# First attention layer: the last eight x2 tiles are projected behind the last sums, SyncE's order of stores changes, and x2 has seven buffers

**Trace summary.** How to read it: one execution, slowest core, us unless ns; L and a number is a source line. 1 busy time by engine, 2 the same in 40 slices (tenths; PEclk the granted TensorE clock), 3 DMA queues, 4 the chain that set the end, 5 groups by cost and what they waited for, 6 DMA issues and landing times. The chain is left out here.

```text
span 997.2 us, 14851 instructions
## 1 busy us (share of the span) xinstructions
PE 795.7 (80%) x4576; PEld 522.4 (52%) x4576; DVE 702.3 (70%) x2265; ACT 341.5 (34%) x952; POOL 429.7 (43%) x434
## 2 busy tenths in 40 slices
PE   6979999999999999436678879975656777868871
PEld 5835555555555545125566657763435555644751
DVE  4688788878888872428788889972456578872783
ACT  0513424324334233200112213232534456641573
POOL 1410000000000017776777777707777777700155
PEclk9999999999999999757898999995788799997897
DMA  9676787877876123456789889934358976625022
GB/s 293 74 74 108 127 125 142 126 118 125 134 131 119 61 77 103 127 172 201 226 251 279 267 283 291 320 124 135 102 155 173 202 197 181 195 64 167 17 82 72
DMA packets 82244, 155.15 MB, mean 156 GB/s; under 512 B 17394, under 2 KB 46068, under 8 KB 82161
## 3 DMA queue, kind: packets, MB, share of 16 engines
q0 software_dynamic: 31120, 95.06, 45.7%
q1 hardware_dynamic: 51040, 59.10, 17.4%
HBM read 184.24 MB, written 34.73 MB: 220 GB/s over the span
## 5 line engine op out<-in xcount | busy, mean ns | idle before, releaser
L500 PE MATMUL ps<-s_region,s_adj 128*128 128x512 f16 x1024 | 243.0, 381 | 0.0
L1197 POOL DMA_INDIRECT s_region<-x,s_region x143 | 151.9, 1062 | 68.3 <-issue 42.4
L500 PEld LDWEIGHTS ps<-s_region,s_adj 128*128 128x128 fp8e4 x1024 | 98.1, 98 | 114.4 <-issue 19.3
L1197 POOL DMA_INDIRECT s_region<-rows,s_region x133 | 133.2, 1002 | 45.4 <-issue 41.5
L293 POOL DMA_DIRECT2D s_adj<-in_adj_tiles x32 | 17.2, 539 | 260.7 <-PE ps L427 230.7
L1558 PE MATMUL ps<-s_region,s_cf 128*128 128x256 f32 x350 | 95.3, 428 | 40.9 <-ACT s_region L1591 40.7
L1621 DVE CUSTOM_DVE_ANT_0 ps<-s_region 128x256 f32<-128x256 f32 x175 | 69.0, 458 | 52.4 <-DMA s_region<-x,s_region 40.4
L1558 PEld LDWEIGHTS ps<-s_region,s_cf 128*128 128x128 f32 x350 | 71.2, 214 | 62.7 <-ACT s_region L1591 49.6
L1591 ACT ACTIVATE s_region<-s_region 128x256 f32<-128x256 f32 x175 | 73.3, 495 | 1.0
L1800 POOL DMA_INDIRECT out_x<-s_region x32 | 31.1, 972 | 87.0 <-ACT s_region L1894 85.2
L1287 PE MATMUL ps<-s_region,s_cf 128*128 128x256 f32 x266 | 68.6, 412 | 0.0
(11 more groups left out here) (260 smaller groups left out, 1598.0 us busy)
## 6 DMA issues: line engine op xcount, KB each, us to landing
s_adj<-in_adj_tiles POOLq DMA_DIRECT2D x38, 512.0 KB, 8.9
rows<-s_region SPq DMA_DIRECT2D x32, 264.0 KB, 2.5
s_region<-in_xx SPq DMA_DIRECT2D x32, 256.0 KB, 5.7
rows<-s_region SPq DMA_DIRECT2D x32, 256.0 KB, 2.9
s_adj<-in_xT SPq DMA_DIRECT2D x4, 1024.0 KB, 9.6
x<-s_comb SPq DMA_DIRECT2D x32, 128.0 KB, 4.2
q<-s_weights SPq DMA_DIRECT2D x32, 128.0 KB, 4.6
s_region<-x SPq DMA_DIRECT2D x32, 128.0 KB, 2.5
```

Of the source, the lines that this page charges most:

```text
L500: mm = pe.matmul(BANK_A[a % 2], adj8[:, a, c, :], xp[:, c, :], start=(c == 0), stop=(c == T - 1))
L1197: pool.indirect_dma_start(out=out_ap, out_offset=None, in_=src, in_offset=bass.IndirectOffsetOnAxis(ap=idx, axis=0), bounds_check=last, oo ...
```

**Timings so far.**

| what | us |
|---|---|
| median of three runs | 1000.69 |
| profiled execution, its own time | 999.07 |
| its span | 997.2 |
| TensorE busy in the span | 795.7 (80%) |
| VectorE busy | 702.3 (70%) |
| GpSimd busy | 429.7 (43%) |
| ScalarE busy | 341.5 (34%) |
| mean granted TensorE clock | 0.914 of full |

**Computes.**

```python
x = _layernorm(x + _L0_gnn_ref(x, adj, ...))
x = _layernorm(x + _L1_gnn_ref(x, adj, ...))   # first attention layer: x2 is its result
x = _layernorm(x + _L2_gnn_ref(x, adj, ...))   # second attention layer, on x2
x = _layernorm(x + _L3_gnn_ref(x, adj, ...))

def _L2_gnn_ref(X, adj, Wq, Wk, Wv, Wo, bo):
    Q = X @ Wq.T; K = X @ Wk.T; V = X @ Wv.T
    scores = jnp.einsum('nd,md->nm', Q, K) * scale
    scores = jnp.where(adj == 0, -jnp.inf, scores)
    out = jax.nn.softmax(scores, axis=-1) @ V
    return out @ Wo.T + bo
```

**Patch.**

`x2` gets seven buffers, of which three stay in `comb` and four lie in a seventh spared adjacency tile; the ring keeps its size. A fourth semaphore joins the x2 stores. From tile 28 on, the loops of TensorE and ScalarE take up no `project`, `turn`, `query2` or `turned`; the eight open tiles 24 to 31 follow in a loop of their own after the last sum on TensorE and after the last `normalize` on ScalarE. SyncE stores query t-2 behind x2 tile t only up to t = 26, then the rest of x2, then queries 25 to 31.

```diff
-SPARED = 6
-SPARE1 = SPARED * N // 4
+SPARED = 7
+SPARE1 = (SPARED - 1) * N // 4
...
-        X_STORED = ("row_out", "x_out1", "x_out2")
+        X_STORED = ("row_out", "x_out1", "x_out2", "x_out3")
...
-            XB = 3
+            XB = 7
+            HELD = 4
...
-            x2b = [comb[:, D * k:D * k + D] for k in range(XB)]
+            x2b = [comb[:, D * k:D * k + D] for k in range(3)] + [spared[:, SPARE1 + D * k:SPARE1 + D * k + D] for k in range(XB - 3)]
+            def x_out(t):
+                return X_STORED[t % len(X_STORED)]
...
             def sync(sp):
                 sp.wait_ge(s["kv_done"], T)
                 load_pair(sp, S, "WQ2", "WK2")
-                for t in range(T + 2):
-                    if t < T:
-                        sp.wait_ge(S["x_ready"], t + 1)
-                        sp.dma_start(x2[t * P:(t + 1) * P, :], x2b[t % XB]).then_inc(S[X_OUT[t % XB]], 16)
-                    if t >= 2:
-                        sp.wait_ge(S["q2_ready"], t - 1)
-                        sp.dma_start(q2[(t - 2) * P:(t - 1) * P, :], qo[(t - 2) % QB]).then_inc(S["q_out%d" % ((t - 2) % QB)], 16)
+                def store_query(t):
+                    sp.wait_ge(S["q2_ready"], t + 1)
+                    sp.dma_start(rows(q2, t), qo[t % QB]).then_inc(S["q_out%d" % (t % QB)], 16)
+
+                for t in range(T):
+                    sp.wait_ge(S["x_ready"], t + 1)
+                    sp.dma_start(rows(x2, t), x2b[t % XB]).then_inc(S[x_out(t)], 16)
+                    if 2 <= t < T - HELD - 1:
+                        store_query(t - 2)
+                for t in range(T - HELD - 3, T):
+                    store_query(t)
...
-                for t in range(T + 4):
+                for t in range(T):
                     if t + 1 < T:
                         turn_own(t + 1)
-                    if 4 <= t != T - 1:
+                    if 4 <= t < T - HELD:
                         project(t - 4)
                     if t + 1 < T:
                         ask(t + 1)
-                    if t < T:
-                        total(t)
-                    if t == T - 1:
-                        project(t - 4)
-                    if 3 <= t < T + 3:
+                    total(t)
+                    if 3 <= t < T - HELD:
                         turn(t - 3)
+                for t in range(T - HELD - 4, T):
+                    project(t)
+                    if t + 1 < T:
+                        turn(t + 1)
...
                     if t >= XB:
-                        act.wait_ge(S[X_OUT[t % XB]], 16 * (t // XB))
+                        act.wait_ge(S[x_out(t - XB)], 16 * ((t - XB) // len(X_STORED) + 1))
                         act.wait_ge(S["turned"], t - XB + 1)
...
-                for t in range(T + 4):
+                for t in range(T + 1):
                     if t + 1 < T:
                         own_turned(t + 1)
-                    if t % 2 and 3 <= t < T or t == T:
+                    if t % 2 and t >= 3 or t == T:
                         last = t - 2 if t == T else t - 3
                         root(last)
                         normalize(last)
                         normalize(last + 1)
-                    if t >= 4:
+                    if 4 <= t < T - HELD:
                         query2(t - 4)
-                    if 3 <= t < T + 3:
+                    if 3 <= t < T - HELD:
                         turned(t - 3)
+                for t in range(T - HELD - 4, T):
+                    query2(t)
+                    if t + 1 < T:
+                        turned(t + 1)
```

More of the change, by code:

```diff
@@ L1213, in first_layer @@
             lg = carve(RING1, SLOTS * H)
-            XB = 3
+            XB = 7
+            HELD = 4
             QB = 3
-            X_OUT = X_STORED
-            x2b = [comb[:, D * k:D * k + D] for k in range(XB)]
             turnt = comb[:, 3 * D:4 * D]
@@ L1250, in sync @@
                 load_pair(sp, S, "WQ2", "WK2")
-                for t in range(T + 2):
-                    if t < T:
-                        sp.wait_ge(S["x_ready"], t + 1)
-                        sp.dma_start(x2[t * P:(t + 1) * P, :], x2b[t % XB]).then_inc(S[X_OUT[t % XB]], 16)
-                    if t >= 2:
-                        sp.wait_ge(S["q2_ready"], t - 1)
-                        sp.dma_start(q2[(t - 2) * P:(t - 1) * P, :], qo[(t - 2) % QB]).then_inc(S["q_out%d" % ((t - 2) % QB)], 16)
-                for k in range(XB):
-                    sp.wait_ge(S[X_OUT[k]], 16 * len(range(k, T, XB)))
+                def store_query(t):
[8 more added lines that the diff above has]
+                    store_query(t)
+                for k, name in enumerate(X_STORED):
+                    sp.wait_ge(S[name], 16 * len(range(k, T, len(X_STORED))))
                 for k in range(QB):
```

**Forecast.** Late projections were to delay tile 0's sum and stall GpSimd before tile 3 by about 5.5 us; with about half a microsecond for the mask load, 1000.7 + 6 = 1006.7 us. It predicted 1006.5, range 1002 to 1011.

**Effect.** New time over old: 1.0121, so slower.

| | before | changed |
|---|---|---|
| median of six runs each, us | 1001.22 | 1011.79 |
| lowest to highest, us | 997.41 to 1002.74 | 1007.62 to 1014.06 |
| ratio, 95% interval | | 1.0121 (1.0096 to 1.0146) |
| profiled execution, its span, us | 997.2 | 1012.1 |
| granted TensorE clock, mean | 0.914 | 0.908 |

The change costs about 12 us: the medians differ by 10.6, and the ratio stands for 12.1 with an interval of 9.6 to 14.6. The traced execution of the changed kernel is 14.9 us longer, but 2.98 us of that lie ahead of anything that the change does: the first gather of the first attention layer starts at 423.36 us instead of 420.38, since the work ahead of it came as much later, and the larger clearing (6.08 us for 5.23) disappears in an idle time that was there. Later times are therefore compared after taking off 2.98, or as durations within one trace.

What follows compares the result with a forecast made beforehand.

Steps and rivals of the forecast that it cites:

- The mechanism: Second attention layer's start: last projection starts VectorE's one-hots, then tile 0's score and sum, which GpSimd's tile 3 gathers need.
- a stall of GpSimd there is not made up: Before tile 3: GpSimd stalls about 5.5 us; gathers follow 0.3 us apart, so nothing makes it up.
- the price of a turn: Projections behind the last normalize: 2.6 us per turn at full clock, 3.5 at dropped clock; four more cost 10.4 to 14.
- the later end: End of the projections before the second attention layer: 7.4 to 11 us later, likeliest 8.5.
- The earlier normalize: End of the first attention layer: four projections leave the last sums, so the last normalize comes 3 us earlier.
- The slack of 3.1 us: Before GpSimd's first gather of tile 3: tile 0's sum may come 3.1 us later without a stall.
- The stores: SyncE between the layers: query 24 ahead of x2 tiles 27 to 31 keeps the last x2 store at about 673 us.
- The seventh mask load: Extra mask load for the seventh spared tile: adds about half a microsecond.
- The strongest way to the other side: Eight projections at full clock: end 6 us later, stall under 3, about 1003 us; chance within 0.3% 0.2, faster 0.07.

**Why the prediction had the direction right and the size too small.**

The change made the kernel about 12 us slower (1011.79 us against 1001.22, ratio 1.0121, 1.0096 to 1.0146), where 1006.5 was forecast (the prediction's own sum gives 1006.7), with 1002 to 1011 as the range. The main cause: eight projections behind the last sums instead of four end 12.8 us later, tile 0 of the second attention layer is summed 13.5 us later, and GpSimd, which needs tile 0's ring slots for tile 3, stands idle for 12.07 us in the middle of a chain of gathers that sets the pace. With slots of its own for tile 3, and the eight projections still behind the last sums, the kernel took 1001.34 us, the time of the kernel before within its interval; with four late projections instead of eight and the buffers and the seventh spared tile left in, 999.28. (The execution whose trace was taken ran 2.98 us late before anything of the change acts; differences between the two traces are given without these.)

**The mechanism** held in all links but one. The prediction said: the last projection starts VectorE's one-hots, these lead to tile 0's score and sum, the sum frees the slots, and GpSimd needs them. But the one-hots do not end last. They were ready at 704.71 us, and TensorE turned them only from 710.54 on, because a product of weights stands ahead of that in its program, and this waited until 706.01 for loads that SyncE issues once the last query is stored. Both branches begin at the last projection, so its delay is passed on either way; but what ended last was the store, the loads and the product, 5.8 us behind the one-hots (5.9 in the kernel before). No run changed that branch.

The prediction also held that a stall of GpSimd there is not made up. It is not: all the later gathers stand behind it in GpSimd's program, and the last one came 13.3 us later. VectorE's own late start is made up: with tile 3 in other slots VectorE waited 30.0 us for gathered rows, where it had waited 40.4 in the kernel before.

**The step that failed is the price of a turn.** The prediction said 2.6 us at the full clock and 3.5 at the lower, 10.4 to 14 us for four more turns, and took 8.5 us in all for the later end. Measured: 3.77 us for each of the four, 15.1 us together. Two errors lie in it.
- The 3.5 was the mean of two steps, from one turn over the next to the start of VectorE's one-hots. But the second step ended with a projection and not with a turn; it lacked the copy and the way to the next turn. The full step was in the trace of before, 675.43 to 679.20, 3.77 us:

```profile
679.20 0.66 PE L1295 MATMUL ps<-s_cf,s_comb 128*128 128x128 f32 x2 [0.56 <-ACT s_weights L1365]
```

- Some of the four were taken at the full clock. The trace of before had the clock already down by the last two turns, at 675.43 and 679.20 (below, the third figure from the end, 0.50, is the granted clock from 676 to 680 us), and every turn that is added behind that point is added at the low clock. In the changed kernel one step took 2.58 us and all the others 3.76 to 3.78.

```profile
676.00:680.00 4.00, 2.82 (x7) 1.46 (x6) 0.00 (x0) 0.87 (x3) 3.08 (x4) 0.50 0.32 98
```

**The earlier normalize** was put at 3 us and came to 2.3 (the first turn behind it at 673.56, less 2.98, against 672.85 for the turn that followed before). So the projections ended 15.1 - 2.3 = 12.8 us later instead of 8.5.

**The slack of 3.1 us** before tile 3 was read 0.8 us too large. It was counted from SyncE's load of tile 3, which follows tile 0's sum (717.91), to GpSimd's first gather of that tile (721.01). But where GpSimd does wait for the sum, its gather comes 0.83 us behind that load (735.22 and 734.39), so 2.3 us were spare. Tile 0's sum came 13.5 us later, 0.7 more than the projections, and the gather of tile 3 13.5 - 2.3 = 11.2 us later, where the prediction had 8.5 - 3.1, about 5.5. Where the 0.7 us come from no run settles.

**The stores** behaved as forecast: query 24 stood in front of the last five x2 tiles, and the first gather came only 0.15 us sooner. Putting all x2 in front of that query did start the gathers earlier but only made the wait before tile 3 16.09 us long (1010.63 us), as the sum of tile 0 sets its end.

**The seventh mask load** was priced at half a microsecond, without a row behind it. With everything of it left in and only four late projections the ratio was 0.9998 (0.9972 to 1.0024); half a microsecond lies inside that interval, so no run shows the term.

**The strongest way to the other side**, the clock staying full so that the projections end only 6 us later, was priced at about 1003 us. It did not happen by itself, but with matmuls that nobody reads in TensorE's gaps it did: the projections ended 5.9 us later and the kernel took 1003.09 us.

**What to carry to other kernels.**

Work that is moved "behind the end" of a stage is only free if nothing in the next stage waits for it: follow its end through the next stage, along the branch that ends last, to the first buffer that is used again, and compare with the slack there. Price a step of a dependent chain from one start to the same point of the next, at the clock that holds where the step is added, not by a mean that ends at another event. A buffer of a ring that is taken again early can turn a delay that its own engine would make up into a stall of the engine that sets the pace.

**What the runs showed of the hardware.**

TensorE's granted clock fell to half, the lower of its two levels (1.2 of 2.4 GHz), by 676 us in the changed kernel, after TensorE had waited 3.04 us for a copy of ScalarE's and then gone from step to step with gaps; it stayed there to the end of the projections. The turns and projections are short, and yet half clock made a step of copies and matmuls 3.77 us long instead of 2.58; ScalarE's copies took 0.38 us in both. With matmuls that nobody reads in those gaps the clock stayed at full to 690 us, and the kernel took 1003.09 us instead of 1011.79. That extra work on an engine shortens a chain on the same engine by a quarter was not expected in this size.

The Trainium skill, page "TensorE: Matmul & The Clock Gate", section on the HAM clock gate, says that the default state is throttled and that activity releases the throttle. The traces agree that activity decides: the granted clock was 0.50 in the stretches with gaps and 1.00 in the same stretches with fillers. That the lower level is the default no run here shows.
